# Values' projection written straight into its rows, first weights through ScalarE's queue, and a reordered start of attention

## The edit

- Start: the first quarter of w_up is issued by ScalarE's queue, the first part of cond_w by SyncE's; 7 of the products on zeros stay ahead of the first conditions, and 5 follow them.
- `values(g)`: 16 products (one sequence, one half of the heads, one half of the contraction each) write the output partitions in which `v_bd` wants them; ScalarE copies them into `v_bd` in two halves; `v_raw` and the 8 transfers go.
- Keys: ScalarE copies the raw keys out of PSUM to SBUF; VectorE's four masked copies read that, and the values' product waits for the raw copy alone.
- Order: `hyper(3)` runs ahead of the keys; some steps of ScalarE, VectorE and GpSimd in stage A change places; the load of w_hyper's second chunk is issued ahead of w_attn.

```diff
-WARM_UP = 14
+WARM_UP = (7, 5)
@@ SyncE
-                def place_values(g):
-                    if g == 0:
-                        sp.wait_ge(v_zero, 1)
-                    sp.wait_ge(v_made, g + 1)
-                    for p in range(2):
-                        for j in range(2):
-                            sp.dma_start(v_bd[j * L:(j + 1) * L, g * BS + p:(g + 1) * BS:2, j].rearrange("p i a b -> p i (a b)"),
-                                         v_raw[p * L:(p + 1) * L, :, j * P:(j + 1) * P]).then_inc(v_ld[g], 16)
+                sp.dma_start(condw_in[:, 0:NB + D], cond_w[:, 0:NB + D]).then_inc(cond_in_ld, 16)
                 load_x_t(0)
-                sp.dma_start(up_in(0, 0), w_up[0][:, 0:512]).then_inc(up_first_ld, 16)
-                sp.dma_start(up_in(0, 1), w_up[0][:, 512:1024]).then_inc(up_ld[0], 16)
...
                 load_hyper(0)
+                load_hyper(1)
                 sp.dma_start(wb[:, :, :, :].rearrange("p a c d -> p (a c d)"), w_attn).then_inc(wb_ld, 16)
-                load_hyper(1)
...
-                place_values(0)
...
-                place_values(1)
@@ ScalarE
-                act.dma_start(condw_in[:, 0:NB + D], cond_w[:, 0:NB + D]).then_inc(cond_in_ld, 16)
+                act.dma_start(up_in(0, 0), w_up[0][:, 0:512]).then_inc(up_first_ld, 16)
+                act.dma_start(up_in(0, 1), w_up[0][:, 512:1024]).then_inc(up_ld[0], 16)
...
+                def keys_raw(g):
+                    act.wait_ge(k_done, g + 1)
+                    wait(act, km_made, 4 * g)
+                    act.activation(k_raw[:, :], proj_bank(g, KEY)[:, :], ACT.Identity).then_inc(k_raw_made, 1)
                 def values_out(g):
                     act.wait_ge(v_done, g + 1)
-                    if g:
-                        act.wait_ge(v_ld[g - 1], 4 * 16)
-                    act.activation(v_raw[:, :, :].rearrange("p a b -> p (a b)"), proj_bank(g, VALUE)[:, :], ACT.Identity).then_inc(v_made, 1)
+                    act.wait_ge(v_zero, 1)
+                    for j in range(2):
+                        rows = slice(j * L, (j + 1) * L)
+                        act.activation(v_bd[rows, g * BS:(g + 1) * BS, j].rearrange("p i a b -> p i (a b)"),
+                                       proj_bank(g, VALUE)[rows, :].rearrange("p (i n) -> p i n", n=P), ACT.Identity).then_inc(v_made, 1)
...
+                hyper_out(3)
                 quants(2)
+                keys_raw(0)
                 quants_out(2)
+                queries_out(0)
                 quants(3)
-                queries_out(0)
-                hyper_out(3)
                 values_out(0)
...
                     if b == 3:
+                        keys_raw(1)
                         ffn_high(2, 1)
@@ VectorE
-                    dve.wait_ge(k_done, g + 1)
+                    dve.wait_ge(k_raw_made, g + 1)
                     for j in range(4):
-                        dve.tensor_scalar(km[g][:, j].rearrange("p a b -> p (a b)"), proj_bank(g, KEY)[:, :],
+                        dve.tensor_scalar(km[g][:, j].rearrange("p a b -> p (a b)"), k_raw[:, :],
                                           mask[:, 2 + j:3 + j], None, ALU.mult).then_inc(km_made, 1)
@@ TensorE
                 def values(g):
-                    pe.wait_ge(km_made, 4 * (g + 1))
-                    for i in range(2):
+                    pe.wait_ge(k_raw_made, g + 1)
+                    for s in range(BS):
                         for c in range(DC):
-                            tok = slice(i * P, (i + 1) * P)
-                            ins = pe.matmul(proj_bank(g, VALUE)[:, i * D:(i + 1) * D], hb[g][:, c, tok], wb[:, VALUE, c],
-                                            start=(c == 0), stop=(c == DC - 1))
+                            for j in range(2):
+                                ins = pe.matmul(proj_bank(g, VALUE)[j * L:(j + 1) * L, s * P:(s + 1) * P], hb[g][:, c, s * L:(s + 1) * L],
+                                                wb[:, VALUE, c, j * P:(j + 1) * P], start=(c == 0), stop=(c == DC - 1))
...
                     if s == 0:
-                        pe.wait_ge(v_ld[g], 4 * 16)
+                        pe.wait_ge(v_made, 2 * (g + 1))
...
-                for _ in range(WARM_UP):
-                    pe.matmul(bank_h[:, :], quant[:, 0, 0:P], quant[:, 0, 0:512], start=True, stop=True)
+                warm_up(0)
                 pe.wait_ge(cond_in_ld, 16)
...
                 ins.then_inc(ct0_done, 1)
+                warm_up(1)
...
                 hyper(2)
+                hyper(3)
                 keys(0)
                 quants_turn(2)
                 queries(0)
-                hyper(3)
                 a_down(2)
                 values(0)
```

More of the change, by code:

```diff
@@ L162, in build @@
             [(n, [P, FC, BT], F32R) for n in ("act_hi", "act_lo")])
-        (q0, prob, prob_t, v_raw), (silu, act_f, x_t, x_b, result, down) = shared(
+        (q0, prob, prob_t, k_raw), (silu, act_f, x_t, x_b, result, down) = shared(
             "attn_pad",
             [("q0", [P, DC * BS, 2, L], F32)]
-            + [(n, [P, 2, 512], F32) for n in ("prob", "prob_t")] + [("v_raw", [P, 2, D], F32)],
+            + [(n, [P, 2, 512], F32) for n in ("prob", "prob_t")] + [("k_raw", [P, 512], F32)],
             [(n, [P, 2, BT], F32) for n in ("silu", "act_f")]
@@ L237, in build @@
             sem("b_" + n) for n in ("k_done", "q_done", "v_done", "km_made", "q_made", "v_made"))
-        v_ld = [sem(f"b_v_ld{g}") for g in range(BLOCKS)]
+        k_raw_made = sem("b_k_raw_made")
         score_done, max_done, shift_done, exp_done, p_turned, pt_made, pv_done = (
@@ L438, in _ @@
                 split_up(3)
+                split_a(2)
                 rsqrt_a(1)
-                split_a(2)
                 split_a(3)
@@ L563, in _ @@
                 gelu_of(1, 1)
+                a_high(2)
                 gelu_of(0, 2)
-                a_high(2)
-                gelu_of(1, 2)
                 a_high(3)
@@ L569, in _ @@
                 squares(2, sq_first)
+                gelu_of(1, 2)
+                squares(3, sq_first)
                 gelu_of(0, 3)
-                squares(3, sq_first)
                 act.wait_ge(ct_rows_done, 1)
@@ L834, in _ @@
                         a_scale(2)
-                    if q == 2:
                         a_scale(3)
@@ L1038, in _, with warm_up @@
             def _(pe):
+                def warm_up(part):
+                    for _ in range(WARM_UP[part]):
+                        pe.matmul(bank_h[:, :], quant[:, 0, 0:P], quant[:, 0, 0:512], start=True, stop=True)
                 def conditions():
@@ L1136, in queries @@
                     else:
-                        pe.wait_ge(v_made, 1)
+                        pe.wait_ge(v_made, 2)
                     project(g, QUERY).then_inc(q_done, 1)
                 def values(g):
-                    pe.wait_ge(km_made, 4 * (g + 1))
-                    for i in range(2):
+                    pe.wait_ge(k_raw_made, g + 1)
+                    for s in range(BS):
                         for c in range(DC):
-                            tok = slice(i * P, (i + 1) * P)
-                            ins = pe.matmul(proj_bank(g, VALUE)[:, i * D:(i + 1) * D], hb[g][:, c, tok], wb[:, VALUE, c],
-                                            start=(c == 0), stop=(c == DC - 1))
+                            for j in range(2):
+                                ins = pe.matmul(proj_bank(g, VALUE)[j * L:(j + 1) * L, s * P:(s + 1) * P], hb[g][:, c, s * L:(s + 1) * L],
+                                                wb[:, VALUE, c, j * P:(j + 1) * P], start=(c == 0), stop=(c == DC - 1))
                     ins.then_inc(v_done, 1)
@@ L1178, in attend @@
                         pe.wait_ge(bd_ones_made, 3)
-                        pe.wait_ge(v_zero, 1)
                     if s == 0:
-                        pe.wait_ge(v_ld[g], 4 * 16)
+                        pe.wait_ge(v_made, 2 * (g + 1))
                     if b % 2 == 0:
@@ L1184, in attend @@
                     if b == 2:
-                        pe.wait_ge(v_made, BLOCKS)
+                        pe.wait_ge(v_made, 2 * BLOCKS)
                     turned = prob_t[:, b % 2].rearrange("p (c i t) -> p c i t", c=DC, i=2)
```

## What the kernel has to compute

```python
# A: gated feed-forward, its second product on quantised values
h = x * (scale * rsqrt(mean(x*x) + EPS)); u = h @ up_w.T
val, gate = split(u); h = val * gelu(gate)
x = act_quant(h) @ weight_quant(down_w).T + x
# B: attention of 16 heads of 16, then SwiGLU (stage C)
x = x + a_alpha * attention(gamma * rmsnorm(x) + beta)
x = x + f_alpha * (silu(h @ gate_w.T) * (h @ hidden_w.T) @ out_w.T + out_b)
# C/D: layer norm with a tanh bias, then an adapter whose weights are made per sequence
Wd_b = Wd + (h_lang @ Wdd.T + bdd) * 0.1     # 16 chunks of Wdd, Wdu: "w_hyper"
Wu_b = Wu + (h_lang @ Wdu.T + bdu) * 0.1
x = x + relu(x @ Wd_b.T + bd) @ Wu_b.T + bu
```

## The kernel as it stood

| what | value |
|---|---|
| time, median of 3 runs | 160.16 us (159.14 to 166.92) |
| time of the profiled execution | 160.27 us |
| its span on the slowest core (7); all cores | 158.5 us; 153.8 to 158.5 us |
| TensorE busy | 135.5 us, 85% of the span |
| VectorE, ScalarE, GpSimd busy | 93.1, 77.5, 53.7 us |
| chain that ended last | TensorE 55%, VectorE 15%, DMA 13%, ScalarE 7% |
| of it, transfers v_bd<-v_raw | 4% |
| traffic of the core | 31.69 MB, mean 200 GB/s |

### One profiled run, no edit

How to read it: one execution, slowest core, us unless ns; L and a number is a source line. 1 busy time by engine, 2 the same in 40 slices (tenths; PEclk the granted TensorE clock), 3 DMA queues, 4 the chain that set the end, 5 groups by cost and what they waited for, 6 DMA issues and landing times.

```text
span 158.5 us, 2857 instructions; the slowest of 8 cores (153.8 to 158.5 us)
## 1 busy us (share of the span) xinstructions
PE 135.5 (85%) x1082; PEld 99.0 (62%) x1082; DVE 93.1 (59%) x177; ACT 77.5 (49%) x158; POOL 53.7 (34%) x65
## 2 busy tenths in 40 slices
PE   7859995999969995922999999869999998997862
PEld 2347854757538652412586567447999898996651
DVE  0164696998597328970096676387366488633520
ACT  3095439674554699607335452765434334333341
POOL 3045536400200005944840000203315247998300
PEclk9965999999999999595799999999999999999999
DMA  6799999954959879999679999970429500000012
GB/s 109 216 325 248 241 424 325 306 203 147 294 157 240 296 246 347 238 311 245 203 273 269 351 357 296 312 269 0 72 50 314 167 4 4 0 0 4 0 66 70
DMA packets 10159, 31.69 MB, mean 200 GB/s; under 512 B 1440, under 2 KB 5088, under 8 KB 7456
## 3 DMA queue, kind: packets, MB, share of 16 engines
q1 hardware_dynamic: 10064, 31.42, 65.0%
q10 hardware_dynamic: 80, 0.07, 0.5%
HBM read 28.34 MB, written 2.62 MB: 195 GB/s over the span
## 4 chain that ended last, share of the span: by engine, by line
PE 55%; DVE 15%; DMA 13%; ACT 7%; issue 5%; SPq 2%; POOL 1%; POOLq 0%; DVEq 0%; ACTq 0%
PE bank_h L1094 7%; PE bank_u L75 6%; PE bank_u L77 5%; PE bank_u L76 5%; DMA ring<-w_ffn 5%; DMA ring<-w_up 4%; DMA v_bd<-v_raw 4%; PE bank_u L1114 2%; PE bank_g L1114 2%; PE bank_g L1209 2%; DVE prod L746 2%; DVE prod L771 2%; PE bank_p L77 2%; PE bank_p L75 2%; PE bank_p L76 2%
## 5 line engine op out<-in xcount | busy, mean ns | idle before, releaser
L1094 PE MATMUL bank_h<-ring,small 128*32 128x512 f32 x128 | 18.7, 655 | 2.2 <-ACT hy_out L532 2.0
L404 POOL TENSOR_SCALAR mean_sq<-sumsq 128x2 f32<-128x2 f32 x6 | 1.1, 191 | 54.4 <-ACT xn L489 53.9
L457 POOL TENSOR_TENSOR act_lo<-act_f,act_hi 128x256 fp32r<-128x256 f32 x16 | 11.8, 738 | 21.4 <-ACT act_hi L680 21.4
L450 POOL TENSOR_TENSOR wc_lo<-ring,wc_hi 128x1024 fp32r<-128x1024 f32 x6 | 14.1, 2360 | 5.1 <-ACT wc_hi L540 4.9
L75 PE MATMUL bank_u<-wa_hi,a_hi 128*128 128x512 f32 x22 | 10.4, 474 | 2.7 <-ACT a_hi L500 2.7
L532 ACT ACTIVATE hy_out<-bank_h 128x512 f32<-128x512 f32 x16 | 9.5, 592 | 6.0 <-PE bank_h L1094 6.0
L680 ACT ACTIVATE act_hi<-act_f 128x256 fp32r<-128x256 f32 x16 | 6.7, 418 | 8.9 <-DVE act_f L957 8.9
L616 ACT ACTIVATE prob<-prob 128x512 f32<-128x512 f32 x8 | 5.0, 629 | 12.0 <-DVE prob L889 12.0
L75 PE MATMUL bank_u<-h_hi,wc_hi 128*128 128x256 f32 x32 | 9.3, 292 | 1.3 <-ACT h_hi L544 1.0
L76 PE MATMUL bank_u<-wa_lo,a_hi 128*128 128x512 f32 x22 | 9.6, 438 | 0.0
L77 PE MATMUL bank_u<-wa_hi,a_lo 128*128 128x512 f32 x22 | 9.6, 437 | 0.0
(11 more groups left out here) (194 smaller groups left out, 385.6 us busy)
## 6 DMA issues: line engine op xcount, KB each, us to landing
ring<-w_hyper SPq DMA_DIRECT2D x16, 1024.0 KB, 8.6
ring<-w_ffn SPq DMA_DIRECT2D x3, 1024.0 KB, 8.6
adapter_weights<-hy_out SPq DMA_DIRECT2D x32, 64.0 KB, 4.2
ring<-w_up SPq DMA_DIRECT2D x3, 512.0 KB, 9.3
ring<-w_down SPq DMA_DIRECT2D x1, 1024.0 KB, 13.6
wb<-w_attn SPq DMA_DIRECT2D x1, 1024.0 KB, 17.9
wd<-adapter_weights SPq DMA_DIRECT2D x2, 512.0 KB, 6.8
wu<-adapter_weights SPq DMA_DIRECT2D x2, 512.0 KB, 7.9
```

Source lines behind the costliest of these rows:

```text
L450: pool.tensor_tensor(wc_lo[:, i, cols], slot_of(FFN_PIECE[i])[:, cols], wc_hi[:, i, cols].bitcast(F32), ALU.subtract).then_inc(ffn_lo_made, 1)
L457: pool.tensor_tensor(act_lo[:, m], act_f[:, m % 2], act_hi[:, m].bitcast(F32), ALU.subtract).then_inc(act_lo_made, 1)
L1094: ins = pe.matmul(bank_h[32 * j:32 * (j + 1), :], cond2[:, :], slot_of(HYPER_PIECE[k])[:, j * 512:(j + 1) * 512], start=True, stop=True)
```

## On the chip

New time over old: 0.992, so faster.

The changed kernel took 159.17 us (median of 17 runs), the kernel before in runs beside it 160.63 us. The ratio is 0.992, with a 95% interval of 0.990 to 0.9945: faster by 0.8%, inside 2%, and outside the range that was given. The profiled execution took 158.99 us; its cores span 154.3 to 157.1 us.

What follows compares the result with a forecast made beforehand. The prediction took TensorE to bound the kernel where the change acts. From 160.2 us it took 4.0 (two waits), 0.8 (clock) and 1.5 (start), and added 0.5 (late chunks): 154.4 us, range 151.5 to 158.3.

Steps and rivals of the forecast that it cites:

- the 4.0 us taken off for two waits: TensorE before the first attention product (5.9 us, for v_bd) and at hy_out (2.0 us): 4.0 us saved together.
- the 0.8 us for the clock: After the v_bd wait TensorE stands at half clock (0.50); a shorter wait should return about 0.8 us.
- the 1.5 us for the start: At the start, five products between and weights issued sooner shorten idle time and raise the clock earlier: 1.5 us saved.
- the masked keys, priced at nothing: VectorE's masked key copies become shorter and are not on the path, so no time was counted for them.
- the prediction's own way to no gain, 158.7 us: DMA engines set the pace: hyper(7)'s chunk lands about as before, only 1.5 us at the start remain, 158.7 us.
- The wait for v_bd goes away with its transfers: Before the first attention product: removing the transfers into v_bd removes their 5.9 us wait, though not all comes back.
- 0.5 us lost by chunks that arrive late afterwards: After the removed wait: chunks arrive late because the DMA engines stay nearly full, costing 0.5 us.

## Review

### Why the prediction was wrong

Forecast were 154.4 us (151.5 to 158.3); measured were 159.17 us beside 160.63 us. **The main cause:** the wait of 5.9 us for the transfers into v_bd lay in front of another one of nearly the same end. The product right behind, hyper(7), needs a chunk whose ring slot is still read by hyper(6), so its load begins only there and TensorE gets the chunk 7.0 us later; in the changed kernel TensorE waits 1.7 to 4.9 us for it. With the transfers only issued earlier, and nothing else changed, a chunk wait of 4.1 to 6.8 us stood in the old one's place and the kernel took 161.15 us beside 160.87 us. A second brake came with the change: the masked keys of the second block, now read from SBUF, take 4.5 us in the mean instead of 2.7, and cost 1.4 us in the mean between hyper(8) and hyper(9).

The step that failed is the 4.0 us taken off for two waits, of which 2.4 us came; the 0.8 us for the clock and the 1.5 us for the start were not there, and the masked keys, priced at nothing, cost time. The range up to 158.3 us also left out the prediction's own way to no gain, 158.7 us.

The trace of before already held the first brake. Core 7, SyncE's queue, the end of the values' copy, and the landing of hyper(7)'s load:

```profile
65.55 0.33 SPq L283 DMA_DIRECT2D ring<-w_hyper  x1
65.99 2.94 SPq L299 DMA_DIRECT2D v_bd<-v_raw  x4
```
```profile
55.72 0.60 ACT L612 ACTIVATE v_raw<-bank_g 128x512 f32<-128x512 f32 x1 [1.78 <-PE bank_g L1145]
```
```profile
L283 SPq DMA_DIRECT2D ring<-w_hyper x1: 328/328/328, 65.5 to 65.5; - x1
...
DMA to landing us min/median/max: 7.6/7.6/7.6
```

The values were ready at 56.3 us, and their transfers were issued 9.7 us later, behind hyper(7)'s load, which waits for hyper(6). Both waits of TensorE thus hang on hyper(6). And the chunk landed at 73.1 us, only 1.0 us before the wait for v_bd ended at 74.2 us.

- *The wait for v_bd goes away with its transfers*: right. With the values' part of the change alone the kernel took 159.18 us, all that the whole change reached.
- *4.0 us for this wait and the one for hy_out (ScalarE's copy of a chunk's product) together*: mis-sized; 2.4 us measured from hyper(6) to hyper(7), mean of the cores. The wait for hy_out did not shrink at all (2.0 us before, 2.1 us after). I took it for a wait for the w_ffn load. On core 7 it is ScalarE's own order: two copies wc_hi of 1.0 us each, 1.99 us together, run ahead of hy_out, and before the change ScalarE had waited just 0.29 us for their data.
- *0.8 us back from the clock*: not there. hyper(7) to hyper(8) took 0.4 us longer, and counted from hyper(6) on TensorE's work at half clock was 5.4 us before and 5.1 us after, mean of the cores. Before, the half clock lay mostly in the idle time, on core 7 from 70.6 to 77.4 us with work again from 74.2 us. After, it lay in the work, from 67.9 to 74.7 us with hyper(7) at 69.7 us. A shorter wait left the clock low for longer work there. With the wait filled by products the clock stayed at 1.00 behind it and this stretch took 8.3 us instead of 10.0; the fill ran for 6.1 us, longer than the wait, and the kernel took 160.86 us.
- *1.5 us at the start*: not there. With the start alone put back the kernel took 159.52 us, ratio 0.991 against 0.992. x_turned, issued 0.6 us later (1.33 us against 0.72 us), landed at 7.6 us instead of 3.9, and the first product started at 9.5 us in the mean instead of 9.1. hyper(0) then started at 30.9 us with the new start and at 30.7 us without it, hyper(6) at 61.1 us in both.
- *0.5 us lost by chunks that arrive late afterwards*: of that order. From hyper(9) to the feed-forward 0.1 us were lost, from there to the end 0.4 us, no more than the rows of kernels with the same program there differ.
- *The masked keys become shorter and are not on the path*: wrong in mechanism. In the first block they did become shorter, 1.7 us from first to last instead of 2.7. In the second, GpSimd works at the same time. On core 6 of the changed kernel, and on core 5, the slowest:

```profile
69.03 7.37 POOL L437 TENSOR_TENSOR wc_lo<-ring,wc_hi 128x1024 fp32r<-128x1024 f32 x3 [4.04 <-ACT wc_hi L528]
...
70.91 6.17 DVE L874 TENSOR_SCALAR km<-k_raw,small 128x512 f32<-128x512 f32 x4 [4.05 <-ACT k_raw L599]
...
77.01 0.68 DVE L882 TENSOR_REDUCE s_max<-bank_s 128x8 f32<-128x512 f32 x1
```
```profile
77.84 3.78 DVE L874 TENSOR_SCALAR km<-k_raw,small 128x512 f32<-128x512 f32 x4 [7.89 <-ACT k_raw L599]
```

  One copy takes 0.48 us alone and 2.58 us beside one GpSimd operation of 2.55 us that started 0.25 us earlier. VectorE comes to the next scores on core 6 only at 77.0 us. How much of GpSimd's work the keys meet goes by when hyper(7) starts: at 66.3 and 67.2 us the four copies took 6.2 us, at 68.7 us 4.5 us, and at 69.7 us or later 3.8 to 4.0 us. On core 5 the chunk came late, at 72.1 us, and this brake cost it 0.4 us. The trace of before held the warning, in the normalisation of the same stretch, also read from SBUF. Core 7 of before:

```profile
62.13 7.21 POOL L450 TENSOR_TENSOR wc_lo<-ring,wc_hi 128x1024 fp32r<-128x1024 f32 x3 [0.32 <-ACT wc_hi L540]
62.65 4.33 DVE L783 TENSOR_SCALAR xn<-X,rstd 128x256 f32<-128x256 f32 x2
```

  Two operations took 4.33 us there; on an idle GpSimd the same two took 0.61 us in the changed kernel's trace.
- *The way to no gain: the DMA engines set the pace, 158.7 us*: near in time, half right in cause. The wait for v_bd did become a wait for the ring, but the w_ffn loads ahead matter less than the slot that hyper(6) frees late: with these loads cut to a sixteenth the chunk still came 6.1 us after its load's issue instead of 7.0. The 1.5 us at the start, from which this number was made, were not there, so that it lies near is luck.

The two brakes hide each other: the sooner the chunk comes, the more of GpSimd's work the keys meet. With the keys read from PSUM again the changed kernel kept its ratio of 0.992, with chunk waits of 2.6 to 5.7 us still before hyper(7). With chunks 7 to 15 not loaded it gained nothing either (160.05 us beside 161.12, ratio 0.989), as the keys then took 6.2 us on all cores and hyper(8) to hyper(9) 8.3 us. The kernel before, keys from PSUM, took 156.57 us without these loads. That the keys are what held the changed kernel there is read from these traces; a run with both lifted was not made, and the size of the whole stays open.

The Trainium skill, page "SBUF — State Buffer", section "SBUF: two separate sides", calls the ports that VectorE and GpSimd share an exclusive lock, for VectorE where an instruction runs in a mode that uses two ports: whichever instruction starts first has them to its end, and the other is blocked. The trace agrees, 2.58 us beside 2.55 us. The Trainium skill's page "VectorE: DVE Perf Modes", section "Mode 2×_2P — use both read ports for one tensor", says that this mode needs SBUF operands, as PSUM has one read port for VectorE. The trace agrees in that the copy from SBUF takes 0.48 us and the one from PSUM 0.74 us, and only the first is held up by GpSimd.

### What to carry to other kernels

Before pricing a removed wait, list all that the next two instructions need and when each could be there. Here the next product's chunk, bound to a slot freed only by the product before, landed 1.0 us before the old wait ended on core 7, and moving the transfers alone showed that it is waited for next. Then ask what holds the awaited transfer itself: here its place in SyncE's order, behind a load that waits for a slot. Moving an operand from PSUM to SBUF makes VectorE's instruction shorter only while GpSimd is idle, so look at what GpSimd does in that very stretch. When lifting either of two brakes changes nothing, run the kernel without both as well. And look at the cores one by one: a loss that sits on two early cores hardly shows in the time of the slowest.

### What the runs showed of the hardware

- An fp32 VectorE copy with a scalar factor, 128x512, took 0.48 us from SBUF, 0.74 us from PSUM, and 2.58 us from SBUF beside GpSimd's 2.55 us operation. From PSUM it stayed at 0.74 us beside the same GpSimd work.
- A shorter idle time of TensorE can leave more work at half clock behind it than a longer one: after 3.3 us of idle time 5.0 us (69.7 to 74.7 us), after 5.9 us of it 3.2 us (74.2 to 77.4 us), both on core 7. Products that filled the wait kept the clock at 1.00.
- A 1 MB load reached TensorE 6.1 us after its issue with light traffic ahead of it (DMA share 0.11 on core 7) and 7.0 us after it with the full loads ahead, means of eight cores.
